# A graph kernel's second layer: masks from row numbers spread over partitions, bf16 pieces, and gathers that skip padding

## What was changed

The row numbers of all edges, already in SBUF, are transposed once, stored to DRAM as bf16 and loaded back with each batch's 1,024 numbers repeated on all 128 partitions. ACT makes the mask and the transposed one-hots of a batch from them with two passes; PE no longer transposes one-hots. Row terms and maxima are split into three bf16 pieces, spread by bf16 matmuls, and summed by DVE. The gathered row terms are copied from PSUM for two groups at once. The aggregation alternates between two banks. Pad records hold row number N, and after the first use of a buffer the gathers are told that N - 1 is the last row, so that pads move nothing; buffers keep earlier finite values there. Zeroing layer 0's sums moves from POOL to DVE.

```diff
+    BE = BG * GJ * P
+    RT = NG * GJ // 4
+    assert RT <= P
     assert NS < SKIP and N < NT * P and QUADS % 8 == 0 and NT % 5 == 0 and NT % 4 == 1
 
     rec_dram = nc.dram_tensor("sorted_edges", [NS + NT * GE, REC], F32, kind="Internal").ap()
-    kvx_dram = nc.dram_tensor("node_kvx", [N, KVX], F32, kind="Internal").ap()
-    row1_dram = nc.dram_tensor("node_row1", [N, ROW1], F32, kind="Internal").ap()
+    kvx_dram = nc.dram_tensor("node_kvx", [N + 1, KVX], F32, kind="Internal").ap()
+    row1_dram = nc.dram_tensor("node_row1", [N + 1, ROW1], F32, kind="Internal").ap()
+    rows_dram = nc.dram_tensor("sorted_rows", [NG * GJ, P], BF16, kind="Internal").ap()
...
-        pen = carve(4 * GJ * P // 2).bitcast(BF16).rearrange("p (s n) -> p s n", s=4)
-        hrT = carve(4 * GJ * P // 2).bitcast(BF16).rearrange("p (s n) -> p s n", s=4)
+        hrT = carve(2 * 2 * GJ * P // 2).bitcast(BF16).rearrange("p (s n) -> p s n", s=2)
         gt_x, gt_y = (work[:, v:v + NB * ME].rearrange("p (b e) -> p b e", e=ME)
                       for v in (NT * (H + HR), NT * (H + HR) + NB * ME))
         apart = carve(NB * ME * ME).rearrange("p (b e f) -> p b e f", b=NB, e=ME)
         hq_flat = hq.rearrange("p t n -> p (t n)")
         oneh1 = hq_flat[:, 0:16 * GJ * P].rearrange("p (s c n) -> p s c n", s=16, c=GJ)
-        onehT16 = work[:, 0:16 * GJ * P].rearrange("p (s c n) -> p s c n", s=16, c=GJ)
-        assert 16 * GJ * P <= NT * H
+        rows_bc = work[:, 0:2 * BE].bitcast(BF16).rearrange("p (s n) -> p s n", s=4)
+        onehT1 = work[:, 2 * BE:4 * BE].bitcast(BF16).rearrange("p (s n) -> p s n", s=4)
+        pen = work[:, 4 * BE:5 * BE].bitcast(BF16).rearrange("p (s n) -> p s n", s=2)
+        assert 5 * BE <= NT * H
...
+        trh = ps[0:PARTS, 0, :]
+        agg1 = (ps[:, 5, 0:NH1 * HE], ps[:, 7, 0:NH1 * HE])
...
+            sp.wait_ge(s("rows_t"), 1)
+            sp.dma_start(rows_dram.rearrange("(q p) e -> p q e", p=RT), rows_t[0:RT, :, :]).then_inc(s("rows_out"), 16)
...
+            def load_rows(st):
+                if not st.real():
+                    return
+                if not st.first(4):
+                    sp.wait_ge(s("pen"), st.n - 3)
+                sp.dma_start(rows_bc[:, st.slot(4), :],
+                             rows_dram[bass.ds(st.n * (BG * GJ), BG * GJ), :].rearrange(
+                                 "c e -> (c e)").partition_broadcast(P)).then_inc(rows_bc_in(st.slot(4)), 16)
+
+            run(sp, NB, 4, 0, load_rows)
...
+            pool.memset(zrows.rearrange("p (j n) -> p j n", n=REC)[:, :, H + 2:H + 3], float(N)).then_inc(s("const"), 1)
...
-            pool.memset(acc0[:, :, :], 0.0).then_inc(s("acc0_zero"), 1)
...
+            def last_row(st, ring):
+
+                return N if st.first(ring) else N - 1
...
-                        bass.IndirectOffsetOnAxis(ap=idxB[:, st.slot(8), j:j + 1], axis=0)).then_inc(
+                        bass.IndirectOffsetOnAxis(ap=idxB[:, st.slot(8), j:j + 1], axis=0),
+                        bounds_check=last_row(st, 8), oob_is_err=False).then_inc(
...
-                        bass.IndirectOffsetOnAxis(ap=idxC[:, batch(st).slot(4), st.u % BG, j:j + 1], axis=0)).then_inc(
+                        bass.IndirectOffsetOnAxis(ap=idxC[:, batch(st).slot(4), st.u % BG, j:j + 1], axis=0),
+                        bounds_check=last_row(st, 16), oob_is_err=False).then_inc(
...
+                    if b.real():
+                        act.wait_ge(rows_bc_in(b.slot(4)), ROWS_BC + 16 * b.turn(4) + 16)
+                        if not b.first(2):
+                            act.wait_ge(s("hr_mm"), BG * b.n - BG)
+                        act.activation(pen[:, b.slot(2), :], rows_bc[:, b.slot(4), :], ACT.Abs, bias=far_row[:, 0:1],
+                                       scale=BIG).then_inc(s("pen"), 1)
+                        act.wait_ge(s("pen"), b.n + 1)
+                        if not b.first(4):
+                            act.wait_ge(s("hm_mm"), b.n - 3)
+                        act.activation(onehT1[:, b.slot(4), :], pen[:, b.slot(2), :], ACT.Relu, bias=1.0,
+                                       scale=-1.0 / BIG).then_inc(s("onehT1"), 1)
+                c = st.back(2)
+                if c.u % 2 == 0 and c.real():
+                    act.wait_ge(s("hrT_mm"), pair(c).n + 1)
+                    if not c.first(4):
+                        act.wait_ge(s("hr_mm"), c.n - 2)
+                    act.copy(hrT[0:PARTS, pair(c).slot(2), :], trh).then_inc(s("hrT"), 1)
...
-                if c.real():
-                    r = c.slot(2)
-                    act.wait_ge(s("hrT_mm"), c.n + 1)
-                    if not c.first(4):
-                        act.wait_ge(s("hr_mm"), c.n - 3)
-                    act.activation(pen[:, c.slot(4), :], tr[r], ACT.Copy, bias=-BIG, scale=BIG).then_inc(s("pen"), 1)
-                    if not c.first(16):
-                        act.wait_ge(s("hm_half"), 2 * batch(c).n - 6)
-                    act.copy(onehT16[:, c.slot(16), :, :], tr[r].rearrange("p (c e) -> p c e", c=GJ)).then_inc(
-                        s("onehT1"), 1)
-                    act.copy(hrT[0:PARTS, c.slot(4), :], trh[r]).then_inc(s("hrT"), 1)
...
+            dve.memset(acc0[:, :, :], 0.0).then_inc(s("acc0_zero"), 1)
...
+            link(dve.tensor_tensor(hl[:, :, 1, :], hl[:, :, 0, :], hl_high[:, :, 0, :], ALU.subtract))
+            dve.tensor_tensor(hl[:, :, 2, :], hl[:, :, 1, :], hl_high[:, :, 1, :], ALU.subtract).then_inc(
...
-                dve.scalar_tensor_tensor(hmx[:, r, 1, :, :], zz[:, :, :], SLOPE, zz[:, :, :], ALU.mult,
-                                         ALU.max).then_inc(s("hm_ready"), 1)
+                top_of, high = hmx[:, r, :, 1, :, :], hmx_high[:, r, :, 3 * NH1:6 * NH1]
+                dve.scalar_tensor_tensor(top_of[:, :, 0, :], zz[:, :, :], SLOPE, zz[:, :, :], ALU.mult,
+                                         ALU.max).then_inc(s("hm_steps"), 1)
+                dve.wait_ge(s("hm_steps"), 2 * b.n + 1)
+                dve.tensor_tensor(top_of[:, :, 1, :], top_of[:, :, 0, :], high[:, :, 0:NH1],
+                                  ALU.subtract).then_inc(s("hm_steps"), 1)
+                dve.wait_ge(s("hm_steps"), 2 * b.n + 2)
+                dve.tensor_tensor(top_of[:, :, 2, :], top_of[:, :, 1, :], high[:, :, NH1:2 * NH1],
+                                  ALU.subtract).then_inc(s("hm_ready"), 1)
...
-                    dve.tensor_tensor(acc, acc, ps[:, 5, 0:NH1 * HE], ALU.add).then_inc(
+                    dve.tensor_tensor(acc, acc, agg1[c.slot(2)], ALU.add).then_inc(
...
-                    hme = ps[:, 6, 0:BG * GJ * 2 * NH1].rearrange("p (c n) -> p c n", n=2 * NH1)
+                    spread = ps[:, 6, 0:BG * GJ * 2 * PARTS].rearrange("p (c m q h) -> p c m h q", m=2, q=3, h=NH1)
                     rows = row1_g[:, BG * q:BG * q + BG, :, :].rearrange("p s c n -> p (s c) n")
-                    dve.wait_ge(s("hm_half"), 2 * e.n + 2)
-                    dve.tensor_tensor(ez[:, :, :], hme[:, :, 0:NH1], rows[:, :, HR:HP], ALU.add).then_inc(s("ez"), 1)
+                    dve.wait_ge(s("hm_mm"), e.n + 1)
+                    dve.reduce_sum(hme.rearrange("p c m h -> p (c m) h"),
+                                   spread.rearrange("p c m h q -> p (c m) h q"), axis=AX.X).then_inc(s("hm_sum"), 1)
+                    dve.wait_ge(s("hm_sum"), e.n + 1)
+                    dve.tensor_tensor(ez[:, :, :], hme[:, :, 0, :], rows[:, :, HR:HP], ALU.add).then_inc(s("ez"), 1)
...
+            row_no_s = meta_s.rearrange("p g c n -> p (g c) n")[:, :, 0]
+            for q in range(4):
+                ins = pe.transpose(ps[0:RT, 3, q * P:(q + 1) * P], row_no_s[:, q * RT:(q + 1) * RT], ident[:, :])
+            ins.then_inc(s("rows_mm"), 1)
...
-                    n, r, r16 = st.n, st.slot(2), st.slot(16)
-                    pe.wait_ge(s("oneh1"), n + 1)
+                if st.u % 2 == 0 and st.real():
                     if not st.first(2):
-                        pe.wait_ge(s("hrT"), n - 1)
-                    for j in range(GJ):
-                        pe.transpose(tr[r][:, j * P:(j + 1) * P], oneh1[:, r16, j, :], ident[:, :])
-                    pe.wait_ge(rows_in(r16), rows_base(r16) + 32 * st.turn(16) + 32)
-                    for j in range(GJ):
-                        ins = pe.matmul(trh[r][:, j * P:(j + 1) * P], row1_g[:, r16, j, HP:ROW1].bitcast(BF16),
-                                        ident_b[:, :], start=True, stop=True)
+                        pe.wait_ge(s("hrT"), pair(st).n)
+                    for g in range(2):
+                        r16 = st.slot(16) + g
+                        pe.wait_ge(rows_in(r16), rows_base(r16) + 32 * st.turn(16) + 32)
+                        for j in range(GJ):
+                            c = (g * GJ + j) * P
+                            ins = pe.matmul(trh[:, c:c + P], row1_g[:, r16, j, HP:ROW1].bitcast(BF16),
```

(96 more changed lines are left out.)

47 lines of the change are left out of this document (31 added, 16 removed).

## The program it belongs to

```python
# layer 0 (3125 nodes, 256 features, 53125 edges sorted by row, 8 heads of 32)
xn = layernorm(x); Q, K, V = xn@wq+bq, xn@wk+bk, xn@wv+bv
w_phys = (silu(rbf @ w1 + b1) @ w2 + b2) * cutoff[:, None]
scores = sum(Q[row] * K[col], -1) / sqrt(32) * cutoff[:, None]
combined = xn[col] * w_phys + gate * softmax(scores over heads) * V[col]
x = h + segment_sum(combined, row) @ wo + bo
# layer 1 (4 heads of 64)
h = (x @ W).reshape(n, 4, 64); h_l = (a_l * h).sum(-1); h_r = (a_r * h).sum(-1)
e = leaky(h_l[row] + h_r[col])
m = segment_max(e, row); ex = exp(e - m[row]); denom = segment_sum(ex, row)
out = segment_sum((ex / denom[row])[:, :, None] * h[col], row)
```

## The kernel as it stood

| | us |
|---|---|
| time, median of 3 (2436.76 to 2449.86) | 2439.62 |
| the profiled execution's own time | 2441.2 |
| its span | 2438.9 |
| PE busy | 2086.4 (86%) |
| DVE busy | 1805.3 (74%) |
| ACT busy | 1486.1 (61%) |
| POOL busy | 1450.2 (59%) |

### One profiled run, no edit

The page is one execution under the profiler, slowest core; times in us unless marked ns, Lnnn a source line. Parts: engine busy times, 40 slices in busy tenths (PEclk is TensorE's granted clock), DMA queues, the critical chain, the costliest instruction groups (busy, mean ns, idle before and its releaser), DMA issues.

```text
span 2438.9 us, 45995 instructions
## 1 busy us (share of the span) xinstructions
PE 2086.4 (86%) x10682; PEld 1570.0 (64%) x10683; DVE 1805.3 (74%) x4183; ACT 1486.1 (61%) x5784; POOL 1450.2 (59%) x1468
## 2 busy tenths in 40 slices
PE   0579999999947889899888988858999999999994
PEld 0247777777735777677777776635666666666663
DVE  8983333333326999999999988785888888888886
ACT  2125666666627777777777776457666665666650
POOL 4446777777776555566655555137666665666650
PEclk9999999999978999999999999988999998999996
DMA  8243333333329999999999989023333333333361
GB/s 232 77 191 109 130 131 131 129 132 134 124 93 325 308 314 307 306 307 312 305 311 308 304 297 279 28 63 106 88 88 88 85 86 84 84 89 87 88 76 53
DMA packets 153333, 413.85 MB, mean 170 GB/s; under 512 B 40848, under 2 KB 53045, under 8 KB 153282
## 3 DMA queue, kind: packets, MB, share of 16 engines
q0 software_dynamic: 79360, 301.93, 39.0%
q1 hardware_dynamic: 73922, 111.33, 14.2%
HBM read 328.69 MB, written 84.60 MB: 169 GB/s over the span
## 4 chain that ended last, share of the span: by engine, by line
PE 43%; DVE 22%; issue 11%; DMA 10%; POOL 5%; ACT 5%; DVEq 3%; SPq 0%; ACTq 0%; POOLq 0%
PE ps L1322 12%; DMA arena<-sorted_edges 7%; PE ps L1472 7%; POOL sorted_edges L512 4%; PE ps L1460 4%; PE ps L1308 4%; PE ps L1444 3%; DVE gmx L1178 3%; DVE arena L1016 3%; PE ps L1447 3%; DVE sc L1030 2%; DVE arena L1023 2%; PE ps L1355 2%; PE ps L1358 2%; PE ps L1429 2%
## 5 line engine op out<-in xcount | busy, mean ns | idle before, releaser
L575 POOL DMA_INDIRECT arena<-node_row,idxC x464 | 463.2, 998 | 274.4 <-DVE arena L1207 141.4
L512 POOL DMA_INDIRECT sorted_edges<-work,idxA x416 | 410.9, 988 | 137.8 <-issue 135.0
L1322 PE MATMUL ps<-w_sb,arena 128*128 128x256 f32 x1664 | 387.1, 386 | 0.0
L987 DVE TENSOR_TENSOR work<-ps,b_bc 128x512 f32<-128x512 f32 x208 | 143.8, 692 | 323.5 <-PE ps L1322 323.5
L1322 PEld LDWEIGHTS ps<-w_sb,arena 128*128 128x128 f32 x1664 | 308.0, 190 | 72.2 <-issue 34.4
L532 POOL DMA_INDIRECT work<-node_kvx,idxB x232 | 233.2, 1005 | 172.4 <-DVE arena L1047 57.8
L532 POOL DMA_INDIRECT arena<-node_kvx,idxB x232 | 235.0, 1013 | 155.7 <-issue 54.3
L644 ACT ACTIVATE work<-work 128x256 f32<-128x256 f32 x416 | 188.7, 500 | 194.3 <-DVE work L987 194.3
L1472 PE MATMUL ps<-arena,hq 128*128 128x260 f32 x928 | 275.6, 423 | 36.3 <-DVE work L1173 36.3
L1355 PE MATMUL ps<-arena,work 128*128 128x256 f32 x928 | 254.3, 398 | 58.4 <-issue 37.4
L1178 DVE TENSOR_REDUCE gmx<-ps 128x4 f32<-128x1024 f32 x232 | 282.9, 1219 | 27.6 <-PE ps L1447 27.6
(11 more groups left out here) (186 smaller groups left out, 4328.1 us busy)
## 6 DMA issues: line engine op xcount, KB each, us to landing
arena<-sorted_edges SPq DMA_DIRECT2D x232, 260.0 KB, 5.0
arena<-in_edge_attr SPq DMA_DIRECT2D x25, 512.0 KB, 3.6
node_kvx<-arena SPq DMA_DIRECT2D x24, 384.0 KB, 2.3
arena<-node_row,idxC POOLq DMA_INDIRECT x464, 2.8
sorted_edges<-work,idxA POOLq DMA_INDIRECT x416, 2.5
sorted_edges<-arena SPq DMA_DIRECT2D x25, 260.0 KB, 2.1
sorted_edges<-arena SPq DMA_DIRECT2D x1, 6240.0 KB, 20.7
arena<-node_kvx,idxB POOLq DMA_INDIRECT x232, 5.1
```

What stands on the lines that cost most here:

```text
L512: pool.indirect_dma_start(rec_dram[:, :], bass.IndirectOffsetOnAxis(ap=idxA[:, st.slot(8), c:c + 1], axis=0), recA[:, st.slot(8), c, :], N ...
L575: pool.indirect_dma_start(row1_g[:, st.slot(16), j, :], None, row1_dram[:, :], bass.IndirectOffsetOnAxis(ap=idxC[:, batch(st).slot(4), st. ...
L1322: ins = pe.matmul(ps[:, 5 + t, half * H:(half + 1) * H], hidT[:, r, m, half, t * P:(t + 1) * P], w2_sb[:, m, :], start=m == 0, stop=m == 1)
```

## Timing with the edit

New time over old: 0.9874, so faster.

| | before | after |
|---|---|---|
| time, median, us | 2443.23 (4 runs, 2436.76 to 2449.86) | 2412.18 (4 runs, 2408.43 to 2414.49) |
| span of the profiled execution | 2438.9 | 2411.3 |
| PE busy | 2086.4 | 1939.5 (80%) |
| DVE busy | 1805.3 | 1840.2 (76%) |
| ACT busy | 1486.1 | 1486.4 (62%) |

The ratio is 0.9874, with a 95% interval of 0.9853 to 0.9896: about 31 us less.

The account below looks back on a forecast made before the run. Layer 0 was taken as bound by DMA with DVE nearly as full, layer 1 by PE and DVE together. From 2440 us, -20 for layer 1 and -25 for layer 0 gave 2395 us, range 2340 to 2440 us.

Parts of the forecast that it names:

- Layer 0: Layer 0's transfers: 10.6% of gathered rows vanish; 63 us if bound by DMA alone, taken as -25 us with DVE nearly full.
- Layer 1: Layer 1's loop, bound by PE and DVE together: 60 us of waiting back against +40 us on DVE, net -20 us.
- 60 us of returned waiting: Layer 1: of about 100 us DVE idle over 232 groups, 60 us comes back as two banks let PE run ahead.
- 40 us of added work on DVE: Layer 1: one sum and two dependent steps for each batch of four groups, 0.7 us over 58 batches, +40 us.
- The price of the pieces: DVE in layer 1: a 192-column sum at 0.3 us and two steps of about 0.19 us a batch, +40 us.
- The row numbers' trip, the spread loads and one more group of lag cost a few microseconds: Side costs of the change, claimed to be a few microseconds and hidden or small; no term in the sum.
- The DMA share of 0.91: Layer 0's transfers, read as nearly full beside DVE at 550 of 600 us; lighter transfers taken as -25 us.
- ACT's wait of 60 to 70 us for edge records: Layer 0: ACT waits 70.4 us for edge records to land; named in the forecast without a saving of its own.

## Looking back

### Why the prediction was right, and where its terms were off

The time fell by 31 us where 45 was forecast; it lies in the range. The main cause of what was gained is the second aggregation bank of layer 1, by which PE can aggregate a group while DVE still adds the last one. With one bank put back, and all else of the change kept, the kernel took 2429.1 us instead of 2412.2: 16.9 of the 31 us. The loop over layer 1's groups was 8.4 us longer, and the drain, the stretch from the last maximum to the last addition, 11.7 us; the change had gained 11.4 and 9.7 us there. A wait for stores that the change removes at the start is worth 7.3 us more, and skipping the pads' rows 5.3 us. These three make 29.5 us, each uncertain by a few us. So the rest, the mask from row numbers and the bf16 pieces, came out near nothing net: what PE's lighter work gave back was taken by the work added on DVE.

That the total came so near has luck in it. Layer 0 gave a seventh of its forecast in the two profiles, a new wait took back 12.7 us, and the drain and the start, which the forecast did not have, gave 9.7 and 6.5 us.

- **Layer 1 (forecast -20, measured -21.1, of which 9.7 in the drain).** The forecast set 60 us of returned waiting against 40 us of added work on DVE. In windows of 600 us DVE's idle time fell from 0.53 to 0.33 us a group, 46 us over 232 groups, and its busy time rose from 2.66 to 2.80 us, 31 us: a net of 15, beside 11.4 us measured over the loop. The price of the pieces was sized well: with them left out, in a version whose gathered rows are no longer late, the loop was 43 us shorter, in single profiles; other DVE steps of a batch had become shorter with the change, among them a copy that fell from 299 to 182 ns. The forecast gave the returned waiting to the two banks. That step was only partly right: with one bank put back DVE's idle time was 0.37 us a group, so 36 of the 46 us came back without the second bank, with PE's lighter work, and 10 with it. That 9.7 us would come from the drain, where PE and DVE had taken turns on one bank, was not foreseen as a place.
- **A new wait that the forecast had not seen.** The change makes PE transpose the row terms of two groups in one step, so the second group's gathered rows are wanted a step early; by the code, the lag of one more group in layer 1's later steps also frees each row buffer one group later. PE then stood idle 64 us in 600 for rows, after 0 before. With each group's rows taken in its own step the wait was 1.9 us and the kernel 12.7 us faster, 2399.5 us. "The row numbers' trip, the spread loads and one more group of lag cost a few microseconds" missed this; it took back 12.7 us of what the change could have given.
- **Layer 0 (forecast -25, measured -3.6).** This was the term most at fault. The DMA share of 0.91 was read as a bound shared with DVE, so that lighter transfers would show. With nearly all of layer 0's rows skipped the share fell to 0.30 and layer 0 took 793.9 us, where ten kernels with the same layer 0 took 793 to 802 us; with the pads gathered again it took 808.2 us. So skipping pads is worth about 5 us (2417.5 against 2412.2 us), not 25, and even this is no larger than the scatter of 8 us. The high share did not mean that taking transfers away would give time. ACT's wait of 60 to 70 us for edge records, which the forecast names, was no path either: with nearly all rows skipped it was gone, and the pace stayed. DVE alone was not the bound: halving one of its products saved 60 us of its work and 9 us of time (791.6 against 800.7 us), little more than the scatter. What does pace layer 0 was not found; PE, the busiest engine beside DVE, was not relieved in any run.
- **The start (not in the forecast, -6.5).** The diff removes DVE's wait for the stores of the node table before the edge network, where DVE stood 4.7 us. With that wait put back the kernel took 2419.5 us, 7.3 us more. The removal is in the full diff, though not among the lines of it printed above, and the forecast has no term for it. POOL's zeroing (5.4 us), which moved at the same place, was not what held the start.
- **Where +3 us went, between the layers' loops** (106.9 to 109.9 us in the two profiles), was not tested.

### What to carry to other kernels

When two engines share a loop and hand over one buffer, price the buffer as a term of its own: here a second one gave 16.9 of 31 us, and more of it in the drain at the end (11.7 us) than in the whole loop (8.4 us). The work taken from PE did little more than pay for what was put on DVE. When an edit that should save time on the fullest engine gives nothing, look for a producer that has become late, mend it and try the edit again; here, moving the sum of the three pieces from DVE to PE gave nothing while PE waited for late rows (2412.2 to 2411.5 us), and 21.5 us once it did not (2399.5 to 2378.0 us). Grouping two steps to save an instruction asks for the second one's data a step early, and a lag that looks idle can be in use: one group less of it cost 100 us here.

### What was not expected of the hardware

- A short idle time of PE can be followed by a much longer stretch at half its clock. In the kernel after with the pieces summed on PE, after 1.54 us without work for late rows the granted clock was 0.50 to 0.53 (1.2 GHz) for about 6 us and one aggregation took 2.08 instead of 1.12 us. It did not follow every time: after an idle time of 2.38 us some 9 us earlier, in the same kernel, the clock stayed at 1.00. The Trainium skill, TensorE: Matmul & The Clock Gate, section "What's actually happening", says that the gate follows how busy PE has been recently; the two levels in the trace agree, and a single gap's length did not tell which would come.
- An indirect gather with a stated last row keeps POOL a little longer: 128 rows took 946 ns (median) without a stated bound and 998 ns with it, in both layers. It was 1002 ns in layer 0 with the bound at N, where no pad is skipped, so it is the bound and not the skipping. Lines of layer 1's gathers, before and after:

```profile
L575 POOL DMA_INDIRECT arena<-node_row,idxC x464: 940/946/1439, 1640.9 to 2367.3; - x155
```

```profile
L621 POOL DMA_INDIRECT arena<-node_row,idxC x464: 992/998/1459, 1633.9 to 2350.8; - x155
```

- At each turn of layer 1's loop of 16 groups DVE stands 2.5 us, in the kernel before and after alike (idle times of 2.54 and 2.51 us before the addition, put down to "issue", where the profile shows no releaser). Over some 14 turns that is an estimated 35 us. In the version of 2378.0 us, with each group's rows transposed in a step of their own and the pieces summed on PE, one such stand was 2.53 us again, now put down to PE, whose aggregation had ended some 0.9 us before DVE went on. It was not taken apart.
